# The attention's convolution as plain float32 matmuls in place of three products of high and low parts

## The chip, the cores and the metric

The kernel runs on one core of a Trainium2 chip. The metric is the device time of one execution in microseconds (us). The core has five engines that run their own instruction streams and meet through semaphores: TensorE (PE: matmuls, with a separate record for each load of weights, PEld), VectorE (DVE), ScalarE (ACT), GpSimd (POOL) and SyncE (SP, which here issues most DMAs).

## The reference

The model is one attention-like layer and one mixture of experts. Only the first is touched. x has 4096 rows of 512 (16 x 256 x 512); the context, of the same shape, serves as k and v. There are 32 heads with 8 channels, so that a head is 16 x 8 rows.

```python
kv = jnp.einsum('bhil,bhjl->bijhl', k_, v_)
kv_f = jnp.fft.rfft(kv, n=fft_size)
kernel_f = jnp.fft.rfft(ssm_kernel, n=fft_size)
y = jnp.fft.irfft(kv_f * kernel_f, n=fft_size)[..., :L]
out = y + kv * D[None, None, None, :, None]
out = jnp.einsum('bijhl,bhil->bjhl', out, q_)
...
x = x + _L0_xattn_ref(ctx_2048, ctx_2048, _layernorm(x, axis=-1), L0_xattn_ssm_kernel, L0_xattn_D, 8)
x = x + _L0_ffn_ref(_layernorm(x, axis=-1), ...)
```

So each product of two channels is convolved causally along the 512 positions with the head's kernel; D is added to the kernel's first tap. The result is weighed with the normalised x as q and summed over i.

## The kernel before

**Stages.** `pad_kernels` writes the 32 kernels with 128 zeros ahead of them to DRAM (`kpad`); then come the attention with the router, the shared expert for the first 24 of 32 row tiles, the routed experts, and the last 8 tiles with the output. The work of each stage is a block in which all engines begin and end together.

**The attention** makes one step a head. k and q are transposed so that positions lie on partitions. As k and v are the same, 36 products of channels are enough (L728, `products`, VectorE): kv holds 4 x 16 row groups (block of 128 positions, batch) of 36 columns. The causal convolution is a product with a lower triangular Toeplitz matrix of 4 x 4 blocks of 128: output block lb needs blocks 0 to lb (L583, `convolve`), in two halves of 8 batches (288 columns), 20 block products a head. The Toeplitz blocks are read from `kpad` with overlapping rows, one DMA of 256 KB for each part (L444, `load_kernel`). y goes to two PSUM tiles, `ps_y[lb % 2]`, which VectorE empties by weighing them with q (L767, `weigh`). GpSimd adds the halves of these products (L521, `add_halves`), TensorE sums the rest with plain float32 matmuls against the identity (L603, `sum_terms`) and so transposes the result back.

**High and low parts.** Matmuls run on float32r operands: ScalarE copies kv to `kv_hi` (L655, `high`), GpSimd makes `kv_lo` = kv - `kv_hi` (L513, `low`), and the kernels are split alike in `pad_kernels`. Each block product is three matmuls: high x high, high x low, low x high (L597, L598).

**Order.** Each engine has its own list of stages with a lag in heads (`run_skewed`, L64), and works them in that order, each behind its semaphores. In step s, SyncE loads c and x of head s, zeroes two tiles of `xsort`, loads x of head s-2 again, stores rows of earlier heads, and loads the Toeplitz blocks of head s-1. ScalarE reverses c (s), makes `kv_hi` (s-1), extends k (s) and q (s-1) from PSUM. VectorE makes the products (s-1), weighs blocks 0 and 1 (s-2), adds x (s-4), takes statistics (s and s-4), normalises q (s-1, L745) and x2 (s-5, L754), weighs blocks 2 and 3 (s-2). GpSimd makes the standard deviations' inverses (L501), then `low` (s-1), then the halves (s-2). TensorE convolves blocks 0 and 1 (s-2), transposes k (s) and x2 (s-6), makes the router's logits (s-7), convolves blocks 2 and 3 (s-2), transposes q (s-1), sums the terms (s-3). kv, `kv_hi`, `kv_lo` and the Toeplitz blocks have two buffers each. At steps 1, 3, 5, 7, 32 and 34 the engines also load and split a piece of the shared expert's weights. The router counts with plain float32 matmuls of 256 columns (L294, L295).

Of the kernel before, what the change touches and what calls it, by code (L numbers as in the profile page):

```python
# [6 lines left out]
F32 = mybir.dt.float32  # L7
F32R = mybir.dt.float32r
# [3 lines left out]
ALU = mybir.AluOpType  # L12
ACT = mybir.ActivationFunctionType
AX = mybir.AxisListType

P = 128
# [172 lines left out]
def pad_kernels(nc, s, ssm_kernel, dvec, kpad):  # L189


    L, H = s["L"], s["H"]
    with ExitStack() as c:
        kp = c.enter_context(nc.sbuf_tensor("kp", [H, P + L], F32))
        parts = c.enter_context(nc.sbuf_tensor("kp_parts", [H, 2, P + L], F32R))
        dcol = c.enter_context(nc.sbuf_tensor("dcol", [H, 1], F32))
        loaded, zeroed, added, high_done, low_done, stored = (
            c.enter_context(nc.semaphore(f"kp_{n}")) for n in ("loaded", "zeroed", "added", "high", "low", "stored"))
        block = c.enter_context(nc.Block())

        @block.sync
        def _(sp):
            sp.dma_start(kp[:, P:P + L], ssm_kernel).then_inc(loaded, 16)
            sp.dma_start(dcol[:, :], dvec.rearrange("(h a) -> h a", a=1)).then_inc(loaded, 16)
            sp.wait_ge(low_done, 1)
            sp.dma_start(kpad[:, :, :].rearrange("a h l -> h a l"), parts[:, :, :].bitcast(F32)).then_inc(stored, 16)
            sp.wait_ge(stored, 16)

        @block.vector
        def _(dve):  # L210
            dve.memset(kp[:, 0:P], 0.0).then_inc(zeroed, 1)
            dve.wait_ge(loaded, 32)
            dve.tensor_tensor(kp[:, P:P + 1], kp[:, P:P + 1], dcol[:, :], ALU.add).then_inc(added, 1)

        @block.scalar
        def _(act):
            act.wait_ge(zeroed, 1)
            act.wait_ge(added, 1)
            act.activation(parts[:, 0, :], kp[:, :], ACT.Copy).then_inc(high_done, 1)

        @block.gpsimd
        def _(pool):
            pool.wait_ge(high_done, 1)
            pool.tensor_tensor(parts[:, 1, :], kp[:, :], parts[:, 0, :].bitcast(F32), ALU.subtract).then_inc(low_done, 1)


class Router:
# [129 lines left out]
def attention(nc, s, x, ctx_in, gate_w, kpad, x2_dram, xn_dram, xT_dram, xsort, logits, slots, tops, tile_expert,  # L357
# [18 lines left out]
    with ExitStack() as c:  # L376
# [4 lines left out]
        gate_sb = sb("gate", [P, LB, E])  # L381
        zero = sb("zero", [P, L])
        x_in, x_again, c_in, c_rev, qn = (sb(n, [P, 2, L]) for n in ("x_in", "x_again", "c_in", "c_rev", "qn"))
        toep_hi, toep_lo = sb("toep_hi", [P, 2, L], F32R), sb("toep_lo", [P, 2, L], F32R)
        kext, qext = sb("kext", [P, 2, ROWS, EXT]), sb("qext", [P, 2, ROWS, EXT])
        kv = sb("kv", [P, 2, ROWS, NP])
        kv_hi, kv_lo = sb("kv_hi", [P, 2, ROWS, NP], F32R), sb("kv_lo", [P, 2, ROWS, NP], F32R)
        prods = sb("prods", [P, LB, B, HD, HD])
        halves = sb("halves", [P, 2, LB, FULL, B * HD])
        x2, xn = sb("x2", [P, 2, L]), sb("xn", [P, 2, L])  # L390
# [13 lines left out]
        q_stats, q_moments, q_eps, q_rstd, q_done = (sem("q_" + n) for n in ("stats", "moments", "eps", "rstd", "done"))  # L404
        n_stats, n_moments, n_eps, n_rstd = (sem("n_" + n) for n in ("stats", "moments", "eps", "rstd"))
        c_rev_done, c_turned, q_turned, kext_done, qext_done = (sem(n) for n in ("c_rev", "c_turned", "q_turned", "kext", "qext"))
        kv_done, kv_hi_done, kv_lo_done = (sem(n) for n in ("kv", "kv_hi", "kv_lo"))
        y_done, prods_done, halved, halves_done, summed = (sem(n) for n in ("y", "prods", "halved", "halves", "summed"))
        x2_done, xn_done, xn_turned, xnT_done, xT_lo_done = (sem(n) for n in ("x2", "xn", "xn_turned", "xnT", "xT_lo"))
        logits_done, logits_kept = sem("logits"), sem("logits_kept")  # L410
# [23 lines left out]
        def _(sp):  # L434
# [9 lines left out]
            def load_kernel(pair, u):  # L444

                sp.wait_ge(y_done, LB * no(pair, u))

                for part, dst in enumerate((toep_hi, toep_lo)):
                    src = bass.AP(kpad, (part * H + 2 * pair + u) * (P + L) + 1, [[1, P], [1, L]])
                    sp.dma_start(dst[:, u, :].bitcast(F32), src).then_inc(toep_loaded[u], 16)  # L450

            def fill(pair, u):

# [34 lines left out]
        @block.gpsimd  # L488
        def _(pool):
            pool.memset(zero[:, :], 0.0).then_inc(zeroed, 1)  # L490
            pool.memset(power[:, :], -0.5).then_inc(zeroed, 1)
            router.draw(pool)
            for u in range(2):
                pool.sem_inc(x2_stored[u], 16)
                pool.sem_inc(xn_stored[u], 16)
                pool.sem_inc(xT_stored[u], 16)
            pool.sem_inc(kv_lo_done, 2)
            pool.sem_inc(halves_done, LB)
            pool.wait_ge(zeroed, 2)

            def rstd_of(which, moments_done, eps_done, rstd_done):  # L501
                def stage(pair, u):
                    n = no(pair, u)
                    pool.wait_ge(moments_done, n)
                    pass_waits(pool, s)
                    pool.tensor_scalar(var_eps[:, which, u, :], moments[:, which, u, 1:2], EPS, None, ALU.add)\
                        .then_inc(eps_done, 1)
                    pool.wait_ge(eps_done, n)
                    pool.tensor_tensor(rstd[:, which, u, :], var_eps[:, which, u, :], power[:, :], ALU.pow)\
                        .then_inc(rstd_done, 1)  # L510
                return stage

            def low(pair, u):  # L513
                n = no(pair, u)

                pool.wait_ge(y_done, LB * n)
                pool.wait_ge(kv_hi_done, n)
                pool.tensor_tensor(kv_lo[:, u, :, :], kv[:, u, :, :], kv_hi[:, u, :, :].bitcast(F32), ALU.subtract)\  # L518
                    .then_inc(kv_lo_done, 1)

            def add_halves(lbs):  # L521
                def stage(pair, u):

                    h = 2 * pair + u
                    if lbs[0] == 0:

                        pool.wait_ge(summed, no(pair, u))
                    for lb in lbs:
                        pool.wait_ge(prods_done, LB * h + lb + 1 + LB + 2)
                        pr = prods[:, lb, :, :, :].rearrange("p b s j -> p s b j")  # L530
                        half = halves[:, u, lb, :, :]
                        add = pool.tensor_tensor(half.rearrange("p s (b j) -> p s b j", j=HD), pr[:, 0:FULL],  # L532
                                                 pr[:, FULL:HD], ALU.add)
                        if lb in QUARTERED:

                            add.then_inc(halved, 1)
                            pool.wait_ge(halved, len(QUARTERED) * h + QUARTERED.index(lb) + 1)
                            add = pool.tensor_tensor(half[:, 0:FULL // 2], half[:, 0:FULL // 2], half[:, FULL // 2:FULL], ALU.add)
                        add.then_inc(halves_done, 1)
                return stage  # L540

            run_skewed(pool, H, [beside(pool, split.load), beside(pool, split.reduce),
                                 (1, rstd_of(0, q_moments, q_eps, q_rstd)),
                                 (5, rstd_of(1, n_moments, n_eps, n_rstd)), (1, low), (2, add_halves((0, 1))),
                                 (2, add_halves((2, 3)))], peeled=5)

        @block.tensor
        def _(pe):
# [34 lines left out]
            def convolve(lbs):  # L583
                def stage(pair, u):
                    h = 2 * pair + u

                    pe.wait_ge(toep_loaded[u], 32 * pair + 32)
                    pe.wait_ge(kv_lo_done, h + 1 + 2)
                    for lb in lbs:

                        pe.wait_ge(prods_done, LB * h + lb + 1 + LB)
                        for half in range(2):
                            out = ps_y[lb % 2][:, half, 0:HB * NP]
                            for ib in range(lb + 1):
                                t = slice((lb - ib) * P, (lb - ib + 1) * P)
                                r = slice(ib * B + half * HB, ib * B + (half + 1) * HB)
                                for k, (w, m) in enumerate(((toep_hi, kv_hi), (toep_hi, kv_lo), (toep_lo, kv_hi))):  # L597
                                    mm = pe.matmul(out, w[:, u, t], m[:, u, r, :].rearrange("p b n -> p (b n)"),  # L598
                                                   start=(ib == 0 and k == 0), stop=(ib == lb and k == 2))
                        mm.then_inc(y_done, 1)  # L600
                return stage

# [39 lines left out]
        def _(act):  # L642
# [9 lines left out]
                act.activation(c_rev[:, u, :], bass.AP(whole.tensor, whole.offset, [whole.ap[0], [-1, L]]), ACT.Copy)\  # L652
                   .then_inc(c_rev_done, 1)

            def high(pair, u):  # L655
                n = no(pair, u)

                act.wait_ge(y_done, LB * n)
                act.wait_ge(kv_done, n + 2)
                act.activation(kv_hi[:, u, :, :], kv[:, u, :, :], ACT.Copy).then_inc(kv_hi_done, 1)  # L660

            def extend(dst, src, u, done):
                rows = src[:, :].rearrange("p (r j) -> p r j", j=HD)
                act.activation(dst[:, u, :, 0:HD], rows, ACT.Copy)
# [14 lines left out]
            def keep_turned(pair, u):  # L679
# [7 lines left out]
                act.wait_ge(xT_stored[u], 16 * pair + 16)  # L687
                act.activation(xT[:, u, 0, :], ps_t[:, :], ACT.Copy, scale=X_SCALE).then_inc(xnT_done, 1)

            run_skewed(act, H, [(0, backwards), (1, high), (0, extend_k), beside(act, split.high),  # L690
                                (6, keep_turned), (1, extend_q)], peeled=5)
            router.exponents(act)

# [1 line left out]
        def _(dve):  # L695
# [32 lines left out]
            def products(pair, u):  # L728
                n = no(pair, u)
                dve.wait_ge(kext_done, n + 2)  # L730

                dve.wait_ge(kv_lo_done, n)
                ke = kext[:, u, :, :]
                first = bass.AP(ke.tensor, ke.offset, [ke.ap[0], [EXT, ROWS], [0, FULL], [1, HD]])
                second = bass.AP(ke.tensor, ke.offset, [ke.ap[0], [EXT, ROWS], [1, FULL], [1, HD]])
# [462 lines left out]
def build(nc, x, ctx_in, ssm_kernel, dvec, gate_w, w_gate, w_up, w_down, sw_gate, sw_up, sw_down, out):  # L1198
# [5 lines left out]


    s["LAST_TILES"] = TILES - 3 * E
    kpad = nc.dram_tensor("kpad", [2, H, P + L], F32)
    x2_dram = nc.dram_tensor("x2_rows", [s["TOKENS"], L], F32)
    xn_dram = nc.dram_tensor("xn_rows", [s["TOKENS"], L], F32)
    xT_dram = nc.dram_tensor("xT_rows", [s["TOKENS"], 2 * L], F16)  # L1210
# [72 lines left out]
```

## Time and profile before

| | us |
|---|---|
| runs shown: median (lowest, highest) | 1596.3 (1595.13, 1597.46) |
| profiled execution: span | 1600.7 |
| TensorE busy (share) | 1349.1 (84%) |
| VectorE busy | 1063.9 (66%) |
| GpSimd busy | 666.3 (42%) |
| ScalarE busy | 561.9 (35%) |

The attention fills about the first 660 us of the span; the shares are averages over all stages. A busy TensorE counts matmuls up to their modelled ends, so neighbours overlap: the distance between starts is what one costs in a stream. The granted clock is given as a share of 2.4 GHz: 1.00 is 2.4, 0.50 is 1.2. Idle time is put down to what came last before the engine went on.

### The profile page before, as it was taken

What the parts mean: (1) busy time and instruction counts of PE and PEld (TensorE: products, weight loads), DVE (VectorE), ACT (ScalarE), POOL (GpSimd) and SP (SyncE); (2) the same over time, 40 slices, a digit from 0 to 9 for tenths busy, and PEclk for the clock granted to TensorE, in tenths of its full rate; (3) what the DMA queues carried; (4) which work ended last, traced back from release to release, by engine and by line L of the source; (5) the groups of instructions that cost most, each with busy time, mean ns of one, the idle gap of its engine ahead of it and who ended that gap; (6) DMA issues with size and microseconds to landing.
All of it is one profiled execution on the core that took longest, in us unless ns stands there. A gap on an engine that the chain in (4) does not pass through costs nothing. (4 is left out here: it accounts for less than half of the span.)

```text
span 1600.7 us, 31862 instructions
## 1 busy us (share of the span) xinstructions
PE 1349.1 (84%) x9052; PEld 1004.4 (63%) x9053; DVE 1063.9 (66%) x2140; ACT 561.9 (35%) x989; POOL 666.3 (42%) x566
## 2 busy tenths in 40 slices
PE   1666788898888894379999998799999999997897
PEld 1666788898888894245555554466666666664454
DVE  2887899899999894566776666344444444443687
ACT  2122233333333321133343343244444444443222
POOL 3766699889999992123333332000000000000563
PEclk9787899899998997589999999899999999999899
DMA  4233456556565552445555655222222222222997
GB/s 142 84 116 85 120 151 168 140 159 169 139 165 155 156 138 91 141 151 193 192 192 194 192 195 173 67 84 87 79 85 85 79 87 84 79 88 74 304 319 246
DMA packets 110212, 225.78 MB, mean 141 GB/s; under 512 B 13664, under 2 KB 13664, under 8 KB 110176
## 3 DMA queue, kind: packets, MB, share of 16 engines
q1 hardware_dynamic: 94016, 170.16, 35.6%
q0 software_dynamic: 16160, 55.19, 10.2%
q8 instruction: 17, 0.28, 0.1%
q14 instruction: 19, 0.16, 0.0%
HBM read 130.76 MB, written 94.54 MB: 141 GB/s over the span
## 5 line engine op out<-in xcount | busy, mean ns | idle before, releaser
L598 PE MATMUL a_ps_y<-a_kv_hi,a_toep_hi 128*128 128x288 f32 x640 | 217.4, 340 | 102.1 <-DVE a_prods L794 52.9
L994 POOL DMA_INDIRECT l_g<-y_sorted,slots x64 | 64.3, 1005 | 526.8 <-POOLq L823 485.8
L1015 PE MATMUL e_ps_gu<-gu_hi,e_xT 128*128 x1152 | 282.3, 314 | 0.0
L598 PE MATMUL a_ps_y<-a_kv_lo,a_toep_hi 128*128 128x288 f32 x640 | 209.5, 327 | 0.0
L598 PEld LDWEIGHTS a_ps_y<-a_kv_hi,a_toep_hi 128*128 128x128 f32 x640 | 140.8, 220 | 109.5 <-issue 97.3
L598 PE MATMUL a_ps_y<-a_kv_hi,a_toep_lo 128*128 128x288 f32 x640 | 209.0, 326 | 0.0
L1015 PE MATMUL s_ps_gu<-shared_gu_hi,s_xT 128*128 128x352 f16 x768 | 190.5, 317 | 11.0 <-DMA s_xT<-xT_rows 11.0
L532 POOL TENSOR_TENSOR a_halves<-a_prods 128x512 f32<-128x512 f32 x128 | 185.7, 1464 | 11.3 <-DVE a_prods L794 9.9
L1015 PE MATMUL e_ps_gu<-gu_lo,e_xT 128*128 x576 | 180.6, 314 | 0.0
L518 POOL TENSOR_TENSOR a_kv_lo<-a_kv,a_kv_hi 128x2304 fp32r<-128x2304 f32 x32 | 164.3, 5135 | 22.0 <-ACT a_kv_hi L660 20.5
L1122 DVE SCALAR_TENSOR_TENSOR e_hid<-e_ps_gu,scales,e_gated 128x352 f32<-128x352 f32 x72 | 42.1, 584 | 172.2 <-PE e_ps_gu L1015 172.2
L1015 PEld LDWEIGHTS e_ps_gu<-gu_hi,e_xT 128*128 128x128 f16 x1152 | 113.0, 98 | 52.9 <-issue 0.4
L598 PEld LDWEIGHTS a_ps_y<-a_kv_lo,a_toep_hi 128*128 128x128 f32 x640 | 141.5, 221 | 0.0
L1051 PE MATMUL e_ps_y<-down_hi,e_hT 128*128 (+1 forms) x432 | 140.3, 379 | 1.0 <-ACT e_hT L1090 1.0
L598 PEld LDWEIGHTS a_ps_y<-a_kv_hi,a_toep_lo 128*128 128x128 f32 x640 | 140.4, 219 | 0.0
L1015 PE MATMUL s_ps_gu<-shared_gu_lo,s_xT 128*128 128x352 f16 x384 | 121.6, 317 | 0.0
L1015 PEld LDWEIGHTS s_ps_gu<-shared_gu_hi,s_xT 128*128 128x128 f16 x768 | 75.8, 99 | 53.5 <-DMA s_xT<-xT_rows 11.7
L612 PE MATMUL a_ps_sum<-ident,a_halves 128*128 128x128 f32 x896 | 107.0, 278 | 0.0
L612 PEld LDWEIGHTS a_ps_sum<-ident,a_halves 128*128 128x128 f32 x896 | 104.2, 194 | 0.0
L736 DVE TENSOR_TENSOR a_kv<-a_kext 128x2048 f32<-128x2048 f32 x32 | 99.2, 3101 | 0.9 <-ACT a_kext L665 0.9
L785 DVE TENSOR_TENSOR a_prods<-a_ps_y,a_qext 128x512 f32<-128x512 f32 x128 | 87.1, 680 | 17.6 <-PE a_ps_y L598 17.6
L1051 PE MATMUL s_ps_y<-shared_down_hi,s_hT 128*128 128x512 f16 (+1 forms) x288 | 95.4, 386 | 1.0 <-ACT s_hT L1090 1.0
(182 smaller groups left out, 2744.6 us busy)
## 6 DMA issues: line engine op xcount, KB each, us to landing
x_sorted<-a_zero SPq DMA_DIRECT2D x72, 256.0 KB, 5.8
e_x<-x_sorted SPq DMA_DIRECT2D x72, 256.0 KB, 2.7
y_sorted<-e_y SPq DMA_DIRECT2D x72, 256.0 KB, 2.0
a_c_in<-in_ctx SPq DMA_DIRECT2D x32, 256.0 KB, 6.7
a_x_in<-in_x SPq DMA_DIRECT2D x32, 256.0 KB, 6.5
a_toep_hi<-kpad SPq DMA_DIRECT2D x32, 256.0 KB, 5.4
a_toep_lo<-kpad SPq DMA_DIRECT2D x32, 256.0 KB, 7.0
a_x_again<-in_x SPq DMA_DIRECT2D x32, 256.0 KB, 3.5
```

The costliest lines, as they stand in the source:

```text
L518: pool.tensor_tensor(kv_lo[:, u, :, :], kv[:, u, :, :], kv_hi[:, u, :, :].bitcast(F32), ALU.subtract)\
L532: add = pool.tensor_tensor(half.rearrange("p s (b j) -> p s b j", j=HD), pr[:, 0:FULL], pr[:, FULL:HD], ALU.add)
L598: mm = pe.matmul(out, w[:, u, t], m[:, u, r, :].rearrange("p b n -> p (b n)"), start=(ib == 0 and k == 0), stop=(ib == lb and k == 2))
L612: mm = pe.matmul(ps_sum[:, lb * P:(lb + 1) * P], halves[:, u, lb, k, :], ident[:, :], start=(k == 0), stop=(k == terms - 1))
L736: dve.tensor_tensor(kv[:, u, :, 0:FULL * HD].rearrange("p r (d j) -> p r d j", d=FULL), first, second, ALU.mult)
L785: dve.tensor_tensor(pat(0, [[HD, FULL], [1, HD]]), yat(0, [[HD, FULL], [1, HD]]), qat(0, [[1, FULL], [1, HD]]), ALU.mult)
L994: pool.indirect_dma_start(out=g[:, m % SL, k, :], out_offset=None, in_=y_dram[:, :], in_offset=bass.IndirectOffsetOnAxis(ap=slots[:, k, t: ...
L1015: mm = pe.matmul(out, xT[:, x_slot(w), a, kb, :], b[:, bass.ds(e, 1), kb, k * F:(k + 1) * F].rearrange("p a f -> p (a f)"), start=(kb == 0 ...
L1051: mm = pe.matmul(ps_y[:, u, :], hT[0:n, u, a, fb, :], b[0:n, bass.ds(e, 1), fb, :].rearrange("p a f -> p (a f)"), start=(fb == 0 and k == ...
L1122: dve.scalar_tensor_tensor(hid[:, u, :], ps_gu[u][:, 1, 0:F], scales[:, bass.ds(e, 1), 1:2].rearrange("p a k -> p (a k)"), gated[:, u, :], ...
```

## The change

The convolution takes kv and the Toeplitz blocks as plain float32: one matmul for each block product instead of three. `kv_hi`, `kv_lo` and their stages on ScalarE and GpSimd go, as do the split of the kernels in `pad_kernels`, half of `kpad`, and the second Toeplitz DMA of a head. VectorE's products, which waited until `kv_lo` of two heads before was made, now wait until that head's convolution is over. TensorE waits for kv where it waited for `kv_lo`.

```diff
@@ pad_kernels
-            sp.wait_ge(low_done, 1)
-            sp.dma_start(kpad[:, :, :].rearrange("a h l -> h a l"), parts[:, :, :].bitcast(F32)).then_inc(stored, 16)
+            sp.wait_ge(zeroed, 1)
+            sp.wait_ge(added, 1)
+            sp.dma_start(kpad[:, :], kp[:, :]).then_inc(stored, 16)
...
-        @block.scalar
-        def _(act):
-            act.wait_ge(zeroed, 1)
-            act.wait_ge(added, 1)
-            act.activation(parts[:, 0, :], kp[:, :], ACT.Copy).then_inc(high_done, 1)
-
-        @block.gpsimd
-        def _(pool):
-            pool.wait_ge(high_done, 1)
-            pool.tensor_tensor(parts[:, 1, :], kp[:, :], parts[:, 0, :].bitcast(F32), ALU.subtract).then_inc(low_done, 1)
@@ attention: SyncE, load_kernel
-                for part, dst in enumerate((toep_hi, toep_lo)):
-                    src = bass.AP(kpad, (part * H + 2 * pair + u) * (P + L) + 1, [[1, P], [1, L]])
-                    sp.dma_start(dst[:, u, :].bitcast(F32), src).then_inc(toep_loaded[u], 16)
+                src = bass.AP(kpad, (2 * pair + u) * (P + L) + 1, [[1, P], [1, L]])
+                sp.dma_start(toep[:, u, :], src).then_inc(toep_loaded[u], 16)
@@ GpSimd
-            def low(pair, u):
-                n = no(pair, u)
-
-                pool.wait_ge(y_done, LB * n)
-                pool.wait_ge(kv_hi_done, n)
-                pool.tensor_tensor(kv_lo[:, u, :, :], kv[:, u, :, :], kv_hi[:, u, :, :].bitcast(F32), ALU.subtract)\
-                    .then_inc(kv_lo_done, 1)
...
-                                 (5, rstd_of(1, n_moments, n_eps, n_rstd)), (1, low), (2, add_halves((0, 1))),
+                                 (5, rstd_of(1, n_moments, n_eps, n_rstd)), (2, add_halves((0, 1))),
@@ TensorE, convolve
-                    pe.wait_ge(toep_loaded[u], 32 * pair + 32)
-                    pe.wait_ge(kv_lo_done, h + 1 + 2)
+                    pe.wait_ge(toep_loaded[u], 16 * pair + 16)
+                    pe.wait_ge(kv_done, h + 1 + 2)
...
-                                for k, (w, m) in enumerate(((toep_hi, kv_hi), (toep_hi, kv_lo), (toep_lo, kv_hi))):
-                                    mm = pe.matmul(out, w[:, u, t], m[:, u, r, :].rearrange("p b n -> p (b n)"),
-                                                   start=(ib == 0 and k == 0), stop=(ib == lb and k == 2))
+                                mm = pe.matmul(out, toep[:, u, t], kv[:, u, r, :].rearrange("p b n -> p (b n)"),
+                                               start=(ib == 0), stop=(ib == lb))
@@ ScalarE
-            def high(pair, u):
-                n = no(pair, u)
-
-                act.wait_ge(y_done, LB * n)
-                act.wait_ge(kv_done, n + 2)
-                act.activation(kv_hi[:, u, :, :], kv[:, u, :, :], ACT.Copy).then_inc(kv_hi_done, 1)
...
-            run_skewed(act, H, [(0, backwards), (1, high), (0, extend_k), beside(act, split.high),
+            run_skewed(act, H, [(0, backwards), (0, extend_k), beside(act, split.high),
@@ VectorE, products
-                dve.wait_ge(kv_lo_done, n)
+
+                dve.wait_ge(y_done, LB * n)
```

## Rows read from the trace of the kernel before

**Rows 1.** Busy time by stretch: engines, granted clock (PEclk), DMA share, GB/s.
```profile
212.00:580.70 368.70, 321.30 (x2376) 315.90 (x2375) 345.26 (x596) 119.48 (x176) 335.61 (x221) 0.93 0.57 156
60.70:212.00 151.30, 108.39 (x697) 105.72 (x697) 125.89 (x199) 38.64 (x53) 107.21 (x74) 0.81 0.41 112
```

**Rows 2.** Lines of VectorE from 212 to 580.7 us: busy, mean ns | idle before, releaser.
```profile
L785 DVE TENSOR_TENSOR a_prods<-a_ps_y,a_qext 128x512 f32<-128x512 f32 x88 | 60.0, 682 | 16.6 <-PE a_ps_y L598 16.6
...
L745 DVE TENSOR_SCALAR a_qn<-a_x_in,a_moments,a_rstd 128x512 f32<-128x512 f32 x22 | 45.3, 2061 | 0.0
L754 DVE TENSOR_SCALAR a_xn<-a_x,a_moments,a_rstd 128x512 f32<-128x512 f32 x22 | 33.0, 1501 | 0.0
```

**Rows 3.** Waits of TensorE, 200 to 590 us: total us, times, longest.
```profile
PE a_ps_y L598 <- DMA a_toep_lo<-kpad: 45.6, 22, 2.9
```

**Rows 4.** The tiles qn and xn, whole span: duration ns min/median/max.
```profile
L745 DVE TENSOR_SCALAR a_qn<-a_x_in,a_moments,a_rstd x32: 547/2400/5327, 28.2 to 589.1; 128x512 f32<-128x512 f32 x32
...
L754 DVE TENSOR_SCALAR a_xn<-a_x,a_moments,a_rstd x32: 534/1502/5302, 115.6 to 646.7; 128x512 f32<-128x512 f32 x32
```

**Rows 5.** Timeline of one step, GpSimd and VectorE: start us, duration us.
```profile
353.44 5.16 POOL L518 TENSOR_TENSOR a_kv_lo<-a_kv,a_kv_hi 128x2304 fp32r<-128x2304 f32 x1 [0.72 <-ACT a_kv_hi L660]
...
356.49 2.40 DVE L745 TENSOR_SCALAR a_qn<-a_x_in,a_moments,a_rstd 128x512 f32<-128x512 f32 x1
```

**Rows 6.** Timeline of TensorE: start us, us until the last one's end.
```profile
340.05 0.29 PE L598 MATMUL a_ps_y<-a_kv_lo,a_toep_hi 128*128 128x288 f32 x1
340.18 0.30 PE L598 MATMUL a_ps_y<-a_kv_hi,a_toep_lo 128*128 128x288 f32 x1
...
342.70 0.60 PE L559 MATMUL a_ps_in<-ident,a_qn 128*128 128x128 f32 x4
343.14 3.29 PE L612 MATMUL a_ps_sum<-ident,a_halves 128*128 128x128 f32 x28
...
352.39 0.60 PE L559 MATMUL a_ps_in<-ident,a_c_rev 128*128 128x128 f32 x4
...
354.08 0.38 PE L598 MATMUL a_ps_y<-a_kv_hi,a_toep_hi 128*128 128x288 f32 x1
...
621.89 5.00 PE L612 MATMUL a_ps_sum<-ident,a_halves 128*128 128x128 f32 x28
...
663.49 1.06 PE L295 MATMUL a_ps_sum<-r_mask,r_ones 128*128 128x256 f32 x2
```

**Rows 7.** Two lines of TensorE, whole span: duration ns min/median/max of a record.
```profile
L612 PE MATMUL a_ps_sum<-ident,a_halves x896: 273/275/476, 75.2 to 626.6; 128*128 128x128 f32 x180
...
L295 PE MATMUL a_ps_sum<-r_mask,r_ones x2: 634/634/634, 663.5 to 663.9; 128*128 128x256 f32 x2
```

**Rows 8.** DMA issues: times, KB each, median us from issue to landing.
```profile
a_toep_hi<-kpad SPq DMA_DIRECT2D x32, 256.0 KB, 5.4
a_toep_lo<-kpad SPq DMA_DIRECT2D x32, 256.0 KB, 7.0
```

**Rows 9.** Timeline of the start: preparation of the kernels, ScalarE's first copy.
```profile
11.26 0.15 DVE L213 TENSOR_TENSOR kp<-kp,dcol 32x1 f32<-32x1 f32 x1 [2.07 <-DMA dcol<-in_L_xattn_D]
...
15.15 0.34 SPq L206 DMA_DIRECT2D kpad<-kp_parts  x1
...
21.96 0.63 ACT L652 ACTIVATE a_c_rev<-a_c_in 128x512 f32<-128x512 f32 x1 [8.45 <-DMA a_c_in<-in_ctx]
```

**Rows 10.** Lines of VectorE from 60.6 to 211.9 us.
```profile
L745 DVE TENSOR_SCALAR a_qn<-a_x_in,a_moments,a_rstd 128x512 f32<-128x512 f32 x7 | 19.1, 2731 | 7.5 <-POOL a_rstd L509 7.2 <-issue 0.3
...
L754 DVE TENSOR_SCALAR a_xn<-a_x,a_moments,a_rstd 128x512 f32<-128x512 f32 x5 | 15.1, 3024 | 0.9 <-POOL a_rstd L509 0.9
```

**Rows 11.** Busy time by stretch, for the granted clock (eighth figure: PEclk).
```profile
349.00:352.20 3.20, 3.20 (x16) 3.20 (x14) 3.20 (x5) 1.43 (x2) 3.03 (x5) 0.50 0.11 41
369.40:447.80 78.40, 66.36 (x525) 64.62 (x524) 76.27 (x130) 24.71 (x39) 71.99 (x46) 1.00 0.59 160
...
622.00:625.40 3.40, 3.40 (x18) 3.40 (x18) 1.52 (x4) 0.00 (x0) 1.68 (x4) 0.50 0.78 205
```

More of the change, by code:

```diff
@@ L194, in pad_kernels @@
         kp = c.enter_context(nc.sbuf_tensor("kp", [H, P + L], F32))
-        parts = c.enter_context(nc.sbuf_tensor("kp_parts", [H, 2, P + L], F32R))
         dcol = c.enter_context(nc.sbuf_tensor("dcol", [H, 1], F32))
-        loaded, zeroed, added, high_done, low_done, stored = (
-            c.enter_context(nc.semaphore(f"kp_{n}")) for n in ("loaded", "zeroed", "added", "high", "low", "stored"))
+        loaded, zeroed, added, stored = (
+            c.enter_context(nc.semaphore(f"kp_{n}")) for n in ("loaded", "zeroed", "added", "stored"))
         block = c.enter_context(nc.Block())
@@ L383, in attention @@
         x_in, x_again, c_in, c_rev, qn = (sb(n, [P, 2, L]) for n in ("x_in", "x_again", "c_in", "c_rev", "qn"))
-        toep_hi, toep_lo = sb("toep_hi", [P, 2, L], F32R), sb("toep_lo", [P, 2, L], F32R)
+        toep = sb("toep", [P, 2, L])
         kext, qext = sb("kext", [P, 2, ROWS, EXT]), sb("qext", [P, 2, ROWS, EXT])
         kv = sb("kv", [P, 2, ROWS, NP])
-        kv_hi, kv_lo = sb("kv_hi", [P, 2, ROWS, NP], F32R), sb("kv_lo", [P, 2, ROWS, NP], F32R)
         prods = sb("prods", [P, LB, B, HD, HD])
@@ L406, in attention @@
         c_rev_done, c_turned, q_turned, kext_done, qext_done = (sem(n) for n in ("c_rev", "c_turned", "q_turned", "kext", "qext"))
-        kv_done, kv_hi_done, kv_lo_done = (sem(n) for n in ("kv", "kv_hi", "kv_lo"))
+        kv_done = sem("kv")
         y_done, prods_done, halved, halves_done, summed = (sem(n) for n in ("y", "prods", "halved", "halves", "summed"))
@@ L496, in _ @@
                 pool.sem_inc(xT_stored[u], 16)
-            pool.sem_inc(kv_lo_done, 2)
             pool.sem_inc(halves_done, LB)
@@ L1206, in build @@
     s["LAST_TILES"] = TILES - 3 * E
-    kpad = nc.dram_tensor("kpad", [2, H, P + L], F32)
+    kpad = nc.dram_tensor("kpad", [H, P + L], F32)
     x2_dram = nc.dram_tensor("x2_rows", [s["TOKENS"], L], F32)
```

## The prediction

> **What bounds the kernel now.** I read the profile in this order: busy time by stretch, the lines of VectorE in the steady part of the attention, the waits, and then single steps in the timeline. The attention makes one step per head, 32 heads. Between 212.00 and 580.70 us it runs 22 equal steps [rows 1, 2], so one step is 368.70/22 = 16.76 us. In that stretch VectorE is busy 345 of 369 us, GpSimd 336 and TensorE 321 [rows 1]. Three engines are nearly full, so the question is which one the others wait for. VectorE waits for nothing but 16.6 us of y from TensorE, 0.75 us a step [rows 2]. TensorE waits 45.6 us in the attention's later part for the second (low) Toeplitz load, about 2.1 us at each of 22 places [rows 3]. So VectorE sets the pace.
>
> Part of VectorE's time is not work. Its normalising operation on q lasts 2.06 us on average there and the one on x2 1.50 us, but the shortest of the same shape last 0.55 and 0.53 us [rows 2, 4]. The timeline says why: GpSimd's subtraction that makes the low part of kv runs from 353.44 to 358.60, VectorE starts q at 356.49 and ends it at 358.89, 0.29 us after GpSimd lets go [rows 5]. The excess is 1.51 + 0.97 = 2.48 us a step. Without it and without the wait for y, VectorE would need 16.76 - 2.48 - 0.75 = 13.5 us.
>
> **The change part by part.** *Matmuls of the convolution.* Before: 60 single-record matmuls a head (20 blocks, three products), 0.13 us apart at full clock [rows 6], 7.9 us. After: 20 plain float32 matmuls. The trace has plain float32 matmuls elsewhere: the 14 that sum a head's halves leave 28 records, so each is two records, each with its own weight load. The 28 take 3.29 us, the last lasts 0.275, so one starts every 3.015/27 = 0.112 us for 128 columns [rows 6, 7]. At 2.4 GHz two cycles a column are 0.107; 0.005 is left over. That alone could also be the weight load, which has the same 128 columns. The router's matmul decides: 256 columns at the half clock (1.2 GHz), two records in 1.06 us of which the last lasts 0.634, so 0.426 us apart = 256 x 2/1.2 GHz [rows 6, 7]. The spacing grows with the columns. So a record of 288 columns takes 288 x 2/2.4 + 5 = 245 ns, a block 0.49 us instead of 0.39, and a head 40 x 0.245 = 9.8 us instead of 7.9. This is the price: 1.9 us a step, 61 us over 32 heads of TensorE's time. Bounds: 0.13 us a record, if it streamed a column a cycle as the split matmuls do, gives 5.3 us a head; 0.25 (the 11 ns left over that the split matmuls show beyond 288/2.4 = 120) gives 10.0. I take 9.8, since the rows nearest to it are the same kind of matmul.
>
> *What TensorE does beside it* stays: the transposes of q from 342.70 to 343.14 (0.44), the sums 28 x 0.112 (3.13), and from 352.39 to 354.08 the transposes of k, those of x2 and the logits (1.69) [rows 6]. TensorE's step at full clock becomes 9.8 + 0.44 + 3.13 + 1.69 = 15.06 us. That is above VectorE's 13.5 and below today's 16.76.
>
> *GpSimd's subtraction* (5.16 us) and *ScalarE's rounding copy* go. VectorE's q then meets GpSimd idle or at its 1.5 us adds of halves, and VectorE has 1.5 us of slack against TensorE, so I count its lock as gone. If the lock moved wholly to those adds, VectorE would stand at 13.5 + 1.5 = 15.0, still hidden under TensorE.
>
> *The Toeplitz load* becomes one. TensorE waits now for the second one, issued 0.6 us after the first and landing in 7.0 us against 5.4 [rows 8]. One load is there about 2.2 us earlier, which is the whole 2.1 us wait. The bytes saved (8 MB) lie on queues that are not the bound.
>
> *The moved waits*: VectorE's products now wait for the convolution of two heads before, whose last block VectorE has already consumed one stage earlier in its own order; TensorE now waits for kv, which is made a step before it is read. Both cost nothing. What hides them is that lag of a step.
>
> *The preparation* loses ScalarE's table load and copy and GpSimd's subtraction: the store goes out at 15.15 and can go when the addition of D ends, 11.41 [rows 9], so 3.7 us earlier, and all engines stand behind the end of that block. The table load moves to ScalarE's first copy of the attention, which waits 8.45 us for an input load anyway [rows 9].
>
> *Sum for the steady part.* 15.06 and 0.2 for the hand-overs between engines (an allowance of mine, of the size of the 0.29 above) is 15.25; saved 16.76 - 15.25 = 1.51 a step, 33 us over 22 steps. *Early steps*: from 60.70 to 212 us there are seven steps of 21.6 us [rows 1, 10], in which VectorE also prepares the shared weights. The lock is longer there: 7 x (2.73 - 0.55) for q and 5 x (3.02 - 0.53) for x2, with 8 us of waiting for GpSimd's standard deviations [rows 10], 36 us. TensorE limits what can be had of it: at the granted clock of that stretch, 0.81, its seven steps take 7 x 15.06/0.81 = 130 of 151 us. Bounds: nothing and 21 us; I take 10, about the middle. *The last two steps* (from 580.70): 2, as 1 each. Everything behind the attention is untouched. Sum: 33 + 10 + 2 + 3.7 = 49 us off the profiled execution's 1600.7, so 1552. The median of the runs shown is 1596.3, 4.4 below that execution; I predict 1548 us.
>
> **What the clock does.** The sum wants TensorE at 2.4 GHz, and the granted clock in the steady part is 0.93 now [rows 1]. It was 0.50 from 349.0 on, right behind a wait of 2 us for the Toeplitz load; from 369.4 to 447.8 it is 1.00 throughout [rows 11]. Does plain float32 bring it back? At 621.89 the float32 sums of one head begin and fill TensorE alone for 5.00 us, with the granted clock at 0.50 from 622.0 to 625.4, for 18 records [rows 6, 11]. All 28 at half clock, 0.213 apart, would have taken 6.2 us; so the last ten ran at full clock again. Plain float32 work, with nothing else beside it, raised the clock, and with the wait gone I expect it to stay up.
>
> The Trainium skill (TensorE: Matmul & The Clock Gate, "A second HAM failure mode: psum-queue depth-cycling") says that short idles between groups of matmuls that cycle through PSUM banks let the clock swing between its two levels. By that rule it would go on swinging here, and the result is the first rival below. The trace agrees in part: the same cycling goes on from 369.4 to 447.8 without a fall.
>
> **Rivals.** *The clock stays as it is now*, 0.93 in the steady part: TensorE's step is 15.06/0.93 = 16.2, saved 0.56 x 22 = 12; with 3.7 at the start and half of the early gain, 1576. For it: the falls now come every 17 us or so. Against it: they follow a wait that goes away. *The clock falls to the level of the early steps*, 0.81: 15.06/0.81 = 18.6, 1.8 x 22 = 40 us lost, 3.7 won, 1633: slower. Its place is TensorE waiting each step for y to be consumed and then working at half clock; it decides from a mean clock of 15.06/16.76 = 0.90 downwards. Against it: float32 sums raise the clock, and TensorE would be the engine that never waits. *Another wait takes over* (the single load still late, or VectorE's chain from the last y to the next weighing): the step stays near 16.5, saved 6 + 3.7 + 4: 1583. *A float32 record streams a column per cycle*: TensorE 10.5 a step, then VectorE's 13.5 and some waits, 14.2; 2.5 x 22 = 56 saved, with the other terms 1525. The router's spacing speaks against it.
>
> **How the numbers follow.** Forecast (TensorE-bound at full clock, 1535 to 1566): 0.62. Clock as now: 0.14. Another wait: 0.10. Clock at 0.81 or nearly: 0.09. Cheap float32: 0.05. The range takes the forecast with its early gain of 0 to 21 us, the clock as now and the other wait: 1532 to 1588, which leaves out 0.05 below and about 0.12 above. About 2% (32 us) is what a measurement of this kernel can tell from no change; 1564 is that line. Below it lie most of the forecast and the cheap case, 0.63; above 1628 the second clock case with part of it short of that, 0.08; the rest, 0.29, is within.
>
> **What would show it.** In the changed kernel the convolution's records should be 640 x 2, 0.245 us apart at full clock. The steady step should be 15.1 to 15.4 us, with TensorE over 95% busy and a granted clock near 1.00; VectorE should wait for y more than now (over 1 us a step), q and x2 should last about 0.55 us each, and TensorE's wait for the Toeplitz load should be gone. The forecast is wrong if the clock falls each step, if q still lasts 2 us behind GpSimd's adds, or if the records stand further apart than 0.25 us.

## The result, and the profile after

The changed kernel takes 1532.9 us (median) against 1596.3: a ratio of 0.959 with a 95% interval of [0.956, 0.962], 63 us less. The forecast was 1548, 48 us less. The mechanism came out as forecast, the size did not: by the ratio the time is 1531, 1 us below the range (1532 to 1588).

Busy time by stretch of the changed kernel (columns as in [rows 1]); the three stretches run from VectorE's first products of a head to those of a later one, heads 9 to 31, 2 to 9 and 0 to 2:

```profile
182.38:518.69 336.31, 334.00 (x1939) 283.71 (x1938) 290.54 (x596) 74.67 (x156) 213.67 (x199) 1.00 0.52 154
51.31:182.38 131.07, 106.16 (x552) 87.44 (x551) 99.31 (x200) 23.90 (x46) 70.47 (x67) 0.91 0.40 116
21.52:51.31 29.79, 18.65 (x66) 13.86 (x67) 17.74 (x33) 6.62 (x12) 9.52 (x10) 0.89 0.49 146
```

The first line answers to the first of [rows 1]: 22 steps in 336.31 us, 15.29 each instead of 16.76. TensorE is busy 334 of 336 us and the granted clock is 1.00 (0.93 before). VectorE went from 345 of 369 to 291 of 336, GpSimd from 336 to 214. The pace has passed from VectorE to TensorE.

Lines and waits of the changed kernel. First VectorE from 182.3 to 518.7 us (busy, mean ns | idle before, releaser), then the normalised q over the whole span (ns min/median/max), and TensorE's waits from 180 to 530 us:

```profile
L756 DVE TENSOR_TENSOR a_prods<-a_ps_y,a_qext 128x512 f32<-128x512 f32 x88 | 60.0, 682 | 39.0 <-PE a_ps_y L575 39.0
```
```profile
L716 DVE TENSOR_SCALAR a_qn<-a_x_in,a_moments,a_rstd x32: 545/546/1485, 25.0 to 527.1; 128x512 f32<-128x512 f32 x32
```
```profile
PE a_ps_y L575 <- DMA a_toep<-kpad: 2.1, 7, 0.5
```

VectorE now waits 39.0 us for y, 1.8 a step, where it waited 16.6 [rows 2]. q lasts 0.546 us in the median, 2.40 before [rows 4]. TensorE's recorded wait for the Toeplitz load fell from 45.6 us [rows 3] to 2.1.

Timeline of TensorE (start, us until the last one's end):

```profile
341.29 7.04 PE L575 MATMUL a_ps_y<-a_kv,a_toep 128*128 128x288 f32 x28
348.16 0.60 PE L537 MATMUL a_ps_in<-ident,a_qn 128*128 128x128 f32 x4
```

These are blocks 2 and 3 of one head: 14 block products, 28 records. The last lasts 0.406 us (the shape's duration at full clock), so one starts every (7.04 - 0.406)/27 = 0.246 us.

Where the 63 us came from, by the starts of VectorE's products (L736 before, L707 after) in the two timelines:

| stretch | before, us | after, us | gain | forecast |
|---|---|---|---|---|
| to the first products | 24.72 | 21.52 | 3.2 | 3.7 |
| head 0 to 2 | 35.96 | 29.79 | 6.2 | none |
| head 2 to 9 | 151.32 | 131.07 | 20.3 | 10 |
| head 9 to 31 | 368.74 | 336.31 | 32.4 | 33 |
| head 31 to the router's mask (L328, L317) | 81.26 | 81.79 | -0.5 | 2 |
| behind it | 938.7 | 932.7 | 6.0 | 0 |

The profiled execution of before lies 4.4 us above its median, that of after 0.3 above. No code changed behind the mask, and in the profiled executions of the twelve experiments below that part lasts 929.6 to 935.9 us: 938.7 is a long one, and the last line is no gain of the change.

### The profile page after: what moved, and what is told of

Read it like the earlier page. It is cut to its first block and busy times, and to the rows that moved or that the text cites. A ratio compares the mean times of both kernels' runs of the same rounds, so it can differ in the third digit from the quotient of the medians.

```text
span 1533.2 us, 30342 instructions
## 1 busy us (share of the span) xinstructions
PE 1358.5 (89%) x8412; PEld 946.7 (62%) x8413; DVE 974.4 (64%) x2140; ACT 495.4 (32%) x956; POOL 490.3 (32%) x533
## 5 line engine op out<-in xcount | busy, mean ns | idle before, releaser
L575 PE MATMUL a_ps_y<-a_kv,a_toep 128*128 128x288 f32 x1280 | 338.7, 422 | 40.1 <-DVE a_prods L765 37.6
L575 PEld LDWEIGHTS a_ps_y<-a_kv,a_toep 128*128 128x128 f32 x1280 | 247.2, 197 | 109.0 <-issue 37.6
L510 POOL TENSOR_TENSOR a_halves<-a_prods 128x512 f32<-128x512 f32 x128 | 175.4, 1380 | 142.3 <-DVE a_prods L765 142.1
L707 DVE TENSOR_TENSOR a_kv<-a_kext 128x2048 f32<-128x2048 f32 x32 | 99.4, 3108 | 0.8 <-ACT a_kext L635 0.8
L1053 ACT ACTIVATE e_h<-e_hid,e_hscale 128x352 f16<-128x352 f32 x72 | 42.4, 589 | 151.5 <-DVE e_hscale L1101 151.5
L1022 PE MATMUL e_ps_y<-down_lo,e_hT 128*128 (+1 forms) x216 | 81.8, 379 | 0.0
L952 POOL DMA_INDIRECT x_sorted<-s_to_send,s_rows_at x64 | 66.7, 1043 | 41.1 <-POOL s_rows_at L946 26.6
L516 POOL TENSOR_TENSOR a_halves<-a_halves 128x256 f32<-128x256 f32 x32 | 78.9, 2466 | 2.5
L658 ACT ACTIVATE a_xT<-a_ps_t 128x512 f16<-128x512 f32 x32 | 19.1, 596 | 186.6 <-DMA xT_rows<-a_xT 186.6
```

The source lines that it names most:

```text
L575: mm = pe.matmul(out, toep[:, u, t], kv[:, u, r, :].rearrange("p b n -> p (b n)"), start=(ib == 0), stop=(ib == lb))
L707: dve.tensor_tensor(kv[:, u, :, 0:FULL * HD].rearrange("p r (d j) -> p r d j", d=FULL), first, second, ALU.mult)
L952: pool.indirect_dma_start(out=xsort[:, :], out_offset=bass.IndirectOffsetOnAxis(ap=rows_at[:, i % 2, n:n + 1], axis=0), in_=to_send[:, i % ...
L1022: mm = pe.matmul(ps_y[:, u, :], hT[0:n, u, a, fb, :], b[0:n, bass.ds(e, 1), fb, :].rearrange("p a f -> p (a f)"), start=(fb == 0 and k == ...
L1053: act.activation(h16[:, u, 0, :], hid[:, u, :], ACT.Copy, scale=hscale[:, u, :]).then_inc(h_hi_done, 1)
```

## The experiments

Two theories stood at the start. *Hold*: GpSimd's subtraction held VectorE, and its removal made the whole gain. *Load*: the second Toeplitz load and the clock behind it did. The table gives the steady step (products of head 9 to 31, over 22) and the early stretch (head 0 to 9) of each profiled execution. Each ratio is taken against runs of the kernel before made beside it (medians from 1593.9 to 1599.0 us), so medians of different rows compare only roughly.

| kernel | ratio [95%] | median us | steady step | head 0 to 9 | steady clock |
|---|---|---|---|---|---|
| before | 1 | 1596.3 | 16.76 | 187.3 | 0.93 |
| after | 0.959 [0.956, 0.962] | 1532.9 | 15.29 | 160.9 | 1.00 |
| after, copy put back | 0.959 [0.957, 0.962] | 1534.8 | 15.25 | 164.3 | 1.00 |
| after, copy and subtraction put back | 0.994 [0.992, 0.996] | 1589.1 | 16.49 | 189.8 | 0.99 |
| the same, heads 0 to 8 alone | 0.976 [0.974, 0.978] | 1559.2 | 15.18 | 185.7 | 1.00 |
| after, second load put back | 0.975 [0.972, 0.977] | 1557.9 | 16.14 | 166.0 | 1.00 |
| before, one product | 0.934 [0.932, 0.935] | 1488.9 | 13.47 | 153.0 | 0.86 |
| after, quarters of 2 and 3 | 0.962 [0.960, 0.964] | 1534.9 | 15.10 | 169.8 | 1.00 |
| after, quarters of 1 and 3 | 0.960 [0.957, 0.963] | 1531.9 | 15.14 | 164.9 | 1.00 |
| after, no quarters | 0.961 [0.960, 0.963] | 1533.9 | 15.49 | 156.6 | 1.00 |
| after, load earlier | 0.958 [0.956, 0.959] | 1528.0 | 15.04 | 161.2 | 1.00 |
| load earlier, quarters of 1 and 3 | 0.957 [0.955, 0.958] | 1525.3 | 14.73 | 166.8 | 1.00 |
| before without subtraction | 0.976 [0.974, 0.978] | 1556.6 | 16.17 | 162.4 | 0.95 |
| the same, load earlier | 0.939 [0.936, 0.942] | 1495.9 | 13.51 | 160.4 | 1.00 |

**Copy put back.** ScalarE's `high` of the diff, into a tile that nobody reads.

> The changed kernel, with ScalarE's rounding copy of kv (2.13 us a head) put back into a tile that nobody reads; VectorE's products wait for it two heads later. Theory (the gain came from GpSimd's subtraction and the single Toeplitz load; ScalarE is far from any bound): no change, 1530 to 1537 us, steady step 15.3. Rival (ScalarE's copy delayed the extension of k and q and so the step): 1545 or more, step 15.7 or more.

1534.8 us, no change. ScalarE's part of the change is worth nothing in the time; in this one trace the early stretch is 3.4 us longer.

**Copy and subtraction put back.** TensorE doesn't wait for them; VectorE must not overwrite kv before they have read it, as before.

```diff
+            def low(pair, u):
+                n = no(pair, u)
+                pool.wait_ge(y_done, LB * n)
+                pool.wait_ge(kv_hi_done, n)
+                pool.tensor_tensor(kv_lo[:, u, :, :], kv[:, u, :, :], kv_hi[:, u, :, :].bitcast(F32), ALU.subtract)\
+                    .then_inc(kv_lo_done, 1)
...
+                                 (5, rstd_of(1, n_moments, n_eps, n_rstd)), (1, low), (2, add_halves((0, 1))),
...
                 dve.wait_ge(y_done, LB * n)
+                dve.wait_ge(kv_lo_done, n)
```

> The changed kernel, with ScalarE's copy and GpSimd's subtraction (5.16 us a head) put back into tiles that nobody reads. TensorE does not wait for them. Theory (GpSimd's subtraction held VectorE's normalising of q and x2): q lasts 2 us again, VectorE's step is 13.5 + 2.5 = 16 to 16.5 us and sets the pace, 22 steps cost 15 to 27 us, the early steps about 20 more: 1565 to 1582. Rival (TensorE sets the pace at 15.3 and hides the lock; the gain came from the Toeplitz wait and the clock): 1533 to 1542.

1589.1 us: of the 63 us some 55 are gone again, more than either theory gave. The timeline of this kernel (GpSimd and VectorE, start and duration) shows the hold as before [rows 5]:

```profile
348.79 5.07 POOL L505 TENSOR_TENSOR a_kv_lo<-a_kv,a_kv_hi 128x2304 fp32r<-128x2304 f32 x1 [0.72 <-ACT a_kv_hi L646]
...
351.52 2.63 DVE L733 TENSOR_SCALAR a_qn<-a_x_in,a_moments,a_rstd 128x512 f32<-128x512 f32 x1
```

q begins beside the subtraction and ends at 354.15, 0.29 us behind its end at 353.86. VectorE, busy 356 of the 363 us of 22 steps, is the bound again.

```profile
210.43:573.18 362.75, 343.70 (x1952) 288.96 (x1951) 355.96 (x596) 118.17 (x176) 333.61 (x221) 0.99 0.48 141
```

The Trainium skill (SBUF — State Buffer, "Who interferes with whom") says that VectorE's faster modes and GpSimd exclude each other at a shared pair of ports for a whole instruction. The two traces agree: q waits for the end, whatever is left of the 5.1 us.

**The same for heads 0 to 8 alone**, the two stages returning at once for later heads.

> As the run with copy and subtraction put back, but for heads 0 to 8 alone. Theory (the early steps gained 26 us because there the lock was longest and VectorE was the bound): 18 to 28 us above the changed kernel, 1550 to 1561. Rival (the early gain came from the clock or from fewer DMAs): below 1540.

1559.2 us. Heads 0 to 9 take 185.7 us instead of 160.9, the steady step is 15.18. That takes back 24.8 of the 26.5 us gained in the early stretch. With the copy alone they took 164.3, so 21.4 to 24.8 us of it are the subtraction's.

**Second load put back**, into a tile that nobody reads, with TensorE waiting for both.

```diff
-                sp.dma_start(toep[:, u, :], src).then_inc(toep_loaded[u], 16)
+                for dst in (toep, toep_2):
+                    sp.dma_start(dst[:, u, :], src).then_inc(toep_loaded[u], 16)
...
-                    pe.wait_ge(toep_loaded[u], 16 * pair + 16)
+                    pe.wait_ge(toep_loaded[u], 32 * pair + 32)
```

> The changed kernel, with a second Toeplitz load of 256 KB a head into a tile that nobody reads, which TensorE waits for as before. Theory (one load lands just in time, the second 1.5 to 2 us later, and the clock falls behind that wait): the step becomes 16.5 to 18 us, 1560 to 1590. Rival (TensorE is now the later one, so the second load has slack): 1533 to 1540, TensorE waits under 0.5 us a step for it.

1557.9 us, just below what was expected, and not for the reason given: the clock did not fall. Waits of TensorE from 186.5 to 541.7 us, and the stretch:

```profile
PE a_ps_y L576 <- DMA a_toep<-kpad: 18.8, 21, 1.7
```
```profile
186.53:541.69 355.16, 336.32 (x1939) 284.07 (x1938) 292.01 (x596) 76.04 (x154) 214.53 (x199) 1.00 0.58 161
```

TensorE is busy 336.3 us, 15.29 a step, and the wait of 18.8 us, 0.85 a step, comes on top; the granted clock is 1.00. Neither hold nor load alone is the gain: the subtraction put back costs 1.20 us a step, the second load 0.86, and the change took off 1.47 for both. Two bounds lay close together, 16.49 and 16.14 (both with plain float32 matmuls).

**One product**: the kernel before with high x high alone, no subtraction, one load. It leaves out the low parts.

```diff
-                                for k, (w, m) in enumerate(((toep_hi, kv_hi), (toep_hi, kv_lo), (toep_lo, kv_hi))):
+                                for k, (w, m) in enumerate(((toep_hi, kv_hi),)):
```

> The kernel before, with one product of rounded high parts instead of three and without GpSimd's subtraction; one Toeplitz load. It leaves out the low parts, so the result has less precision than asked. TensorE's step falls to 20 x 0.13 + 5.3 = 7.9 us. Theory (VectorE alone needs 13.5 us once nothing holds it): step 13.5 to 14.2 us, 1500 to 1515. Rival (something else, a load or GpSimd's chain, sets a floor near 15.3): 1530 or more.

1488.9 us, 11 below the expectation. The step is 13.47, VectorE's floor of 13.5 as worked out from the profile of before. In this stretch VectorE is busy 289 of 296 us, and the granted clock of 0.86 costs nothing, since TensorE has slack:

```profile
177.63:473.97 296.34, 227.29 (x1510) 214.42 (x1508) 288.91 (x597) 117.01 (x177) 214.74 (x199) 0.86 0.59 175
```

**Quarters.** `QUARTERED = [LB - 1]` (L374 of the kernel before) says for which blocks GpSimd adds quarters, so that TensorE sums two terms less. It becomes `[2, LB - 1]`, `[1, LB - 1]` and `[]`.

> The changed kernel, with GpSimd adding the quarters of blocks 2 and 3 instead of block 3 alone: TensorE sums 12 terms a head instead of 14, four records of 0.112 us less. Theory (TensorE sets the pace and GpSimd has room while VectorE weighs from PSUM): step 14.85 to 15.0, 32 steps give 9 to 14 us: 1519 to 1525. Rival (the added GpSimd work holds VectorE again): 1533 or more.

> The changed kernel, with the quarters of blocks 1 and 3 added on GpSimd: the same four records less on TensorE, the same 0.7 to 2.7 us more on GpSimd, but right ahead of VectorE's normalising of q and x2. Theory (the lock): q waits for the end of GpSimd's add, 1 to 2 us, VectorE's slack of 1.6 us is used up, and the gain is smaller than with blocks 2 and 3 or gone: step 15.0 to 15.6, 1525 to 1542. Rival (the lock is a matter of the long subtraction only): as with blocks 2 and 3, 1519 to 1525.

> The changed kernel, with no quarters added on GpSimd: TensorE sums 16 terms a head instead of 14, GpSimd has 2.7 us less. Theory (TensorE sets the pace): four records of 0.112 more, step 15.7, 32 steps cost 14 us: 1545 to 1549. Rival (VectorE's products, slower beside GpSimd's quarter add, are part of the loop that sets the step): 1533 or less.

1534.9, 1531.9 and 1533.9 us: all three are like the changed kernel. The first and the third expectation missed the time; the second (1525 to 1542) met it by luck, since the hold that it counted on did not come. The step shows why. With no quarters it is 15.49, the same in every step, and TensorE waits for nothing, here busy through the whole stretch:

```profile
177.00:517.69 340.69, 340.69 (x2027) 292.37 (x2026) 280.24 (x597) 76.15 (x154) 198.77 (x177) 1.00 0.50 152
```

15.49 less four records of 0.112 is 15.04: that is TensorE's own step in the changed kernel, whose 15.29 has waits in it. Fewer sums gain only down to 15.10 and 15.14, as TensorE then waits more for the Toeplitz load (6.4 and 6.5 us from 190 to 500 us, 1.9 in the changed kernel). And the early stretch is longer with more GpSimd work, in one trace each: 156.6 us with no quarters, 160.9 with one block, 164.9 and 169.8 with two; 164.9 is no more than the copy alone gave (164.3). The hold that was expected of the quarters of block 1 did not come: q lasts 0.547 us there, since the add is over 0.17 us before q begins, as the timeline of that kernel shows:

```profile
344.78 0.73 POOL L516 TENSOR_TENSOR a_halves<-a_halves 128x256 f32<-128x256 f32 x1
345.68 0.55 DVE L716 TENSOR_SCALAR a_qn<-a_x_in,a_moments,a_rstd 128x512 f32<-128x512 f32 x1
```

**Load earlier**: the Toeplitz load ahead of the second load of x in SyncE's order, which waits for VectorE's addition.

```diff
-            run_skewed(sp, H, [(0, load_c), (0, fill), (2, load_again), (5, store_x2), (6, store_xn),
-                               (8, store_xT), (1, load_kernel)], peeled=5)
+            run_skewed(sp, H, [(0, load_c), (0, fill), (1, load_kernel), (2, load_again), (5, store_x2), (6, store_xn),
+                               (8, store_xT)], peeled=5)
```

> The changed kernel, with the Toeplitz load moved ahead of the second load of x in SyncE's order, so that it is issued some 11 us earlier in each step. Theory (TensorE's own work is 15.03 us a step, and the steps above that end in short waits for this load): every steady step 15.03 to 15.1 instead of 15.29 on average, 4 to 6 us less than the changed kernel: 1526 to 1530. Rival (the longer steps have another cause, VectorE's chain): 1531 to 1535.

> The Toeplitz load moved earlier and the quarters of blocks 1 and 3 added on GpSimd. Theory (TensorE sets the pace once the load does not): steady step 15.03 - 4 x 0.112 = 14.6 us, 15 us less than the changed kernel over 22 steps, less some us in the early steps: 1516 to 1524. Rival (VectorE's chain from the last y to the next weighing sets the step at about 15): 1528 or more.

1528.0 us, and 1525.3 with the quarters of blocks 1 and 3. The times alone do not tell them from the changed kernel, as the intervals overlap; the steps do. With the load early every step is 15.04, as the theory had it, TensorE busy without a gap:

```profile
181.48:512.33 330.85, 330.85 (x1939) 282.69 (x1938) 290.66 (x596) 73.52 (x154) 213.74 (x199) 1.00 0.48 155
```

15.06 was TensorE's step as summed up before the change, from rows of other matmuls. So the 0.25 us a step by which the changed kernel is longer are the load's, 5.5 us over 22 steps, though only 2.1 us are recorded as waits.

The second run lies between its theory and its rival: four records less should give 14.59 and gave 14.73. Its timeline (TensorE, then VectorE) has 0.93 us from the logits to the next block product, the run with the load earlier alone 0.81 (336.97 to 337.78):

```profile
338.98 0.96 PE L607 MATMUL a_ps_l<-a_gate,a_xnT 128*128 128x8 f32 x8
339.91 7.06 PE L575 MATMUL a_ps_y<-a_kv,a_toep 128*128 128x288 f32 x28
...
339.64 0.21 DVE L765 TENSOR_TENSOR a_prods<-a_ps_y,a_qext 128x64 f32<-128x64 f32 x1
```

That is 0.12 of the missing 0.14. The product goes into the tile that VectorE empties by weighing block 0, and it starts 0.06 us after that ends (339.85); with the load earlier alone it starts 0.38 us after (337.40). So it is a beginning wait for VectorE, as the rival had it.

**Before without the subtraction.** Three float32r products and both loads stay; the second product takes the high part of kv again, so that the sum is not the convolution. Then the same with both loads earlier.

```diff
-                                for k, (w, m) in enumerate(((toep_hi, kv_hi), (toep_hi, kv_lo), (toep_lo, kv_hi))):
+                                for k, (w, m) in enumerate(((toep_hi, kv_hi), (toep_hi, kv_hi), (toep_lo, kv_hi))):
```

> The kernel before with GpSimd's subtraction alone taken out: three float32r products a block and both Toeplitz loads stay, the second product takes the high part of kv again in place of the low one, so the sum is not the convolution. TensorE's step at full clock is 7.9 + 5.26 = 13.2 us. Theory (the subtraction's hold on VectorE is the whole gain, and plain float32 costs TensorE 1.9 us a step of it): step between 13.5 (VectorE) and 15.0 (waits for the second load), 1490 to 1525, that is faster than the changed kernel. Rival (the cheaper matmuls do not matter, the second load and the clock behind it cost as much as they save): 1530 to 1560.

> The kernel before without GpSimd's subtraction and with both Toeplitz loads moved ahead of the second load of x: three float32r products a block stay, the second again with the high part of kv, so the sum is not the convolution. Theory (with hold and late load both gone, what is left is the price of the matmuls: 13.2 us on TensorE against VectorE's 13.4): step 13.4 to 14.0, 1495 to 1512; plain float32 then costs 1.0 to 1.6 us a step against three float32r products. Rival (something else keeps the float32r kernel near 15 to 16): 1528 or more.

1556.6 us: the rival. The hold is gone (q 0.547 us in the median), the early stretch has nearly its whole gain (162.4 us), yet the steady step falls by 0.59 only, to 16.17. TensorE's waits from 190 to 500 us and the stretch say why:

```profile
PE a_ps_y L598 <- DMA a_toep_lo<-kpad: 36.8, 19, 2.5
```
```profile
186.69:542.45 355.76, 313.50 (x2379) 309.31 (x2378) 294.50 (x596) 117.89 (x176) 216.43 (x199) 0.95 0.58 162
```

The wait for the second load stays at 1.9 us where it occurs, and the granted clock at 0.95. With the loads earlier the same matmuls give a step of 13.51, a clock of 1.00 and 1495.9 us:

```profile
184.95:482.20 297.25, 295.88 (x2379) 293.92 (x2378) 290.45 (x596) 116.26 (x175) 215.38 (x199) 1.00 0.68 192
```

So with neither hold nor late load the step is 13.51 with three float32r products and 15.04 with one plain float32 product: 1.5 us apart, some 30 us in the whole kernel (ratio 0.939 against 0.958). The 13.51 is VectorE's floor again rather than the price of the matmuls: VectorE is busy 290 of 297 us there and waits 0.4 us for y from 190 to 500 us. On TensorE the plain product is dearer by more, 40 x 0.246 = 9.8 us a step against 60 x 0.13 = 7.9. The change gains although its matmuls are dearer.

Not shown is whether a kernel with the right sum can have the 13.51, since these two leave out the low part of kv, which some engine would have to make. The kernel before with its loads earlier and the subtraction kept was not run either.

## Why the prediction was right in kind and short in size

- **What bounds the kernel.** Right as far as it went: VectorE's hold was the bound, and its floor of 13.5 us was measured as 13.47. What the text did not say is that the late load was nearly the same bound: with the hold alone taken out of the kernel before, the step was 16.17, far from VectorE's 13.5.
- **The price of a plain float32 product.** Two records of 245 ns forecast, 246 measured. TensorE's step 15.06 forecast; 15.04 where it waits for nothing, 15.29 in the changed kernel against 15.25 forecast with the allowance. That last match is luck, and with it part of the 32.4 us against 33: the allowance of 0.2 us was meant for hand-overs between engines, which cost nothing once the load comes earlier (15.04), and the 0.25 us are the load's. The decision for two cycles a column, from the router's one matmul, was right.
- **The Toeplitz load.** "The whole 2.1 us wait" all but went: 45.6 us became 2.1 in recorded waits, and the load still costs 0.25 us a step. The load has a margin of nearly nothing; moving it ahead took this cost away. In the timeline of the changed kernel the load is issued at 330.36 and needs 5.9 us in the median, so it is there at about 336.3; the sums' 28 records from 333.46 on let the next block product start at 336.59:

```profile
330.36 0.35 SPq L437 DMA_DIRECT2D a_toep<-kpad  x1
...
333.46 3.29 PE L589 MATMUL a_ps_sum<-ident,a_halves 128*128 128x128 f32 x28
336.59 3.17 PE L575 MATMUL a_ps_y<-a_kv,a_toep 128*128 128x288 f32 x12
```
```profile
a_toep<-kpad SPq DMA_DIRECT2D x32, 256.0 KB, 5.9
```

- **The clock.** 1.00 in the steady part, as expected of plain float32. The rule of the Trainium skill that the prediction set against it (TensorE: Matmul & The Clock Gate, "A second HAM failure mode: psum-queue depth-cycling") did not show itself: the same cycling goes on for 336 us at 1.00. But the cause was put too firmly: a wait of 0.85 us a step left the clock at 1.00, so not every wait brings it down. Waits of about 2 us went with a lower clock, 0.93 in the kernel before and 0.95 in the one without subtraction; with the loads earlier those waits and the falls are both gone.
- **Moved waits, ScalarE, preparation.** Nothing, nothing, and 3.2 us against 3.7: the store goes out at 12.43 instead of 15.15 [rows 9], ScalarE's table load lies before its first copy.

```profile
12.43 0.33 SPq L206 DMA_DIRECT2D kpad<-kp  x1
```

- **The early steps: the step that failed.** Forecast 10 us, bounds nothing and 21; measured 26.5. That is 16.5 us more, where the whole forecast fell short by 15. Two things were wrong. Heads 0 to 2 had no term at all and gave 6.2 us. In the kernel before, the subtraction held q there for 5.29 us, to 0.29 us behind its end (GpSimd, VectorE):

```profile
50.33 5.06 POOL L518 TENSOR_TENSOR a_kv_lo<-a_kv,a_kv_hi 128x2304 fp32r<-128x2304 f32 x1
50.39 5.29 DVE L745 TENSOR_SCALAR a_qn<-a_x_in,a_moments,a_rstd 128x512 f32<-128x512 f32 x1 [3.98 <-POOL a_rstd L509]
```

For heads 2 to 9 the text let TensorE limit the gain, at 130 of 151 us, and took the middle of its bounds without a reason for the middle; the stretch gained 20.3, just under the upper bound. TensorE did not limit it: after the change it is busy 106 of 131 us, at a clock of 0.91 and not 0.81, and still waits 24.9 us for VectorE's weighing (39.6 before). VectorE's busy time there fell by 26.6 us, from 125.9 [rows 1] to 99.3, and 20.3 of it came off the steps. TensorE's waits before (60.68 to 212 us) and after (51.31 to 182.38 us):

```profile
PE a_ps_y L598 <- DVE a_prods L794: 39.6, 10, 9.8
PE a_ps_y L575 <- DVE a_prods L765: 24.9, 7, 7.1
```

Of VectorE's 36 us that the text listed, 24.5 of the 28 of hold went; the waits for the standard deviations did not. VectorE's lines on q and x2, 51.2 to 182.3 us, against [rows 10]:

```profile
L716 DVE TENSOR_SCALAR a_qn<-a_x_in,a_moments,a_rstd 128x512 f32<-128x512 f32 x7 | 5.1, 727 | 7.1 <-POOL a_rstd L495 6.8 <-issue 0.3
L725 DVE TENSOR_SCALAR a_xn<-a_x,a_moments,a_rstd 128x512 f32<-128x512 f32 x5 | 4.6, 917 | 0.9 <-POOL a_rstd L495 0.9
```

That the hold is the cause, the kernel before without the subtraction shows best: with its matmuls, loads and copies kept, heads 0 to 9 take 162.4 us instead of 187.3, 24.9 of the 26.5. A higher clock is hardly needed for it: heads 2 to 9 take 131.8 us there at a clock of 0.86, against 131.1 at 0.91 in the changed kernel.

```profile
54.93:186.69 131.76, 99.82 (x686) 97.94 (x685) 99.70 (x199) 38.54 (x53) 70.85 (x67) 0.86 0.46 128
```

- **The last two steps** gave nothing where 2 us were expected; why stays open. What lies behind the attention moved by 6.0 us in the two profiles with no change in its code, within what single executions differ by (929.6 to 938.7 us).

## What to carry to other kernels

When an instruction lasts several times its own minimum, look for what another engine runs meanwhile: removing that can be worth more than the work saved, and here it paid for matmuls that take TensorE 1.9 us a step more. Two bounds can lie on top of each other: put back each part alone before saying which one was the gain, since here the hold alone cost 55 us and the second load alone 25 of the same 63. And give every stretch its own term, the first steps too, and ask in each which engine waits for which: here TensorE waited for VectorE in the early steps, so its own time was no reason to halve what VectorE would gain.

## What was not expected

- The granted clock fell or stayed with no simple tie to waiting: 18.8 us of waits in 22 steps left it at 1.00, 36.8 us in 19 places went with 0.95, and with one product and TensorE 69 us idle in 296 it was 0.86, at no cost.
- GpSimd's adds of halves became shorter without the subtraction ahead of them: in the changed kernel they last 1.36 us in the mean from 190 to 500 us where nothing else of that line was changed; before it was 1.46 from 212 to 580.7, and it is 1.46 again with the subtraction put back (210 to 573 us). How the one acts on the other stays open.
- More work on GpSimd went with longer early steps, by up to 9 us (169.8 against 160.9 for one more quartered block), and less work with shorter ones, by 4. The run with a second load was also 5 us longer there (166.0), and what sets the pace of the early steps after the change stays open.
